# Query and key stacks in blocks of 256 tokens, scratch stores by part, two-tile preparation chunks, and step durations read from a trace

**Profiler page.** One profiled execution on the slowest core, in us unless ns is written; L12 is line 12 of the kernel. 1 busy time (PEld: TensorE's weight loads), 2 busy tenths in 40 slices (PEclk: granted clock), 3 DMA queues, 4 the chain that ended last, 5 costly groups with the idle time before them and its releaser, 6 DMA issues.

```text
span 669.3 us, 12585 instructions; the slowest of 8 cores (658.6 to 669.3 us)
## 1 busy us (share of the span) xinstructions
PE 593.3 (89%) x4808; PEld 290.9 (43%) x4808; DVE 456.8 (68%) x1122; ACT 401.5 (60%) x721; POOL 141.1 (21%) x383
## 2 busy tenths in 40 slices
PE   3679799999999998899899999989996999999955
PEld 3465334564454553442222223333432455545644
DVE  4248669889978538869599999886611876854344
ACT  3324556686768782557566786667785386545721
POOL 6324312203115204002010110120210354100010
PEclk9555979999989996889898999998997899965979
DMA  8672800000001630502300000000037314000000
GB/s 201 150 133 60 133 2 3 3 2 3 1 2 29 116 48 13 84 2 46 51 2 1 3 3 2 2 2 2 3 84 91 57 28 64 3 1 1 10 1 8
DMA packets 37320, 24.25 MB, mean 36 GB/s; under 512 B 6588, under 2 KB 36524, under 8 KB 37036
## 3 DMA queue, kind: packets, MB, share of 16 engines
q1 hardware_dynamic: 37260, 23.45, 19.6%
HBM read 14.10 MB, written 8.91 MB: 34 GB/s over the span
## 4 chain that ended last, share of the span: by engine, by line
PE 67%; DVE 14%; ACT 7%; DMA 5%; SPq 2%; issue 2%; POOL 2%; POOLq 0%; DVEq 0%; ACTq 0%
PE PS L844 17%; PE PS L823 14%; PE PS L800 10%; PE PS L947 10%; DVE NM L1092 9%; PE PS L780 4%; ACT EXPS L975 3%; PE PS L803 3%; PE PS L956 3%; DMA QS<-scratch_parts 3%; PE PS L867 2%; SPq L1466 1%; DMA QS<-CTS 1%; PE PS L813 1%; PE PS L914 1%
## 5 line engine op out<-in xcount | busy, mean ns | idle before, releaser
L975 ACT ACTIVATE EXPS<-PS 128x512 f32<-128x512 f32 x496 | 277.7, 600 | 147.9 <-PE PS L823 144.0
L1092 DVE TENSOR_REDUCE NM<-PS 128x1 f32<-128x512 f32 (+1 forms) x544 | 314.4, 632 | 48.3 <-PE PS L800 24.1
L823 PE MATMUL PS<-QS,KS 64*128 64x256 bf16 (+2 forms) x992 | 195.0, 286 | 18.6 <-ACT EXPS L975 7.1
L800 PE MATMUL PS<-KS,QS 64*128 64x512 bf16 (+1 forms) x544 | 170.7, 396 | 11.1 <-DMA QS<-scratch_parts 6.4
L844 PE MATMUL PS<-EXPS,V 128*32 128x256 f32 (+2 forms) x1984 | 164.9, 409 | 0.8 <-ACT EXPS L975 0.8
L823 PEld LDWEIGHTS PS<-QS,KS 64*128 64x128 bf16 x992 | 65.3, 97 | 158.6 <-issue 57.7
L947 PE MATMUL PS<-HID,W 128*128 128x256 f32 x228 | 72.6, 465 | 6.6 <-ACT HID L1060 4.0
L800 PEld LDWEIGHTS PS<-KS,QS 64*128 64x128 bf16 x544 | 45.7, 98 | 52.4 <-DVE NM L1092 16.7
L844 PEld LDWEIGHTS PS<-EXPS,V 128*32 128x32 f32 x1984 | 41.0, 111 | 51.4 <-issue 40.7
L1365 POOL TENSOR_SCALAR_AFFINE_SELECT EXPS<-EXPS 128x512 f32<-128x512 f32 x48 | 30.5, 637 | 138.1 <-ACT EXPS L975 116.9
L1379 POOL CAST CT<-NM 128x8 bf16<-128x8 f32 (+2 forms) x44 | 8.4, 191 | 232.8 <-DVE NM L1103 132.2
(11 more groups left out here) (116 smaller groups left out, 455.2 us busy)
## 6 DMA issues: line engine op xcount, KB each, us to landing
KS<-scratch_parts SPq DMA_DIRECT2D x16, 192.0 KB, 4.3
scratch_parts<-PARTS SPq DMA_DIRECT2D x30, 96.0 KB, 2.3
QS<-scratch_parts SPq DMA_DIRECT2D x14, 192.0 KB, 5.3
scratch_parts<-PARTS SPq DMA_DIRECT2D x36, 64.0 KB, 2.1
W<-weights SPq DMA_DIRECT2D x1, 2050.0 KB, 15.3
QS<-query_rows SPq DMA_DIRECT2D x6, 256.0 KB, 9.5
KS<-scratch_parts SPq DMA_DIRECT2D x4, 384.0 KB, 9.1
scratch_parts<-PARTS SPq DMA_DIRECT2D x6, 192.0 KB, 2.9
```

Source lines behind the costliest of these rows:

```text
L800: last = pe.matmul(to[:, 0:hi - lo], QS[rows_of(g), l % 2, place(g, j), a * P:(a + 1) * P], KS[rows_of(g), l % 2, place(g, j), lo:hi], sta ...
L823: last = pe.matmul(to[:, k * n * P:(k + 1) * n * P], KS[rows_of(g), l % 2, place(g, j + k), kt * P:(kt + 1) * P], QS[rows_of(g), l % 2, pl ...
L975: act.activation(exps(l, u, g, kt)[:, j:j + many, :], ring_bank(s, many * n).rearrange("p (j n) -> p j n", j=many), ACT.Exp).then_inc(sm[" ...
L1092: dve.tensor_reduce(NM[:, i % 2, (lo - k0 * P) // BANK, a - a0, j:j + 1], ring_bank(s, hi - lo), AXX, ALU.max, negate=True).then_inc(sm["v ...
```

**Starting point.**

- time of three runs, median (lowest to highest): 674.9 us (674.18 to 681.34)
- the profiled execution's own time: 671.03 us
- its span, slowest core: 669.3 us
- TensorE (PE) matmul busy: 593.3 us, 89% of the span
- VectorE (DVE) busy: 456.8 us, 68%
- ScalarE (ACT) busy: 401.5 us, 60%
- GpSimd (POOL) busy: 141.1 us, 21%
- DMA packets: 37320, of which 36524 under 2 KB
- moved by DMA: 24.25 MB

**Task.**

```python
x = x + 0.5 * ffn(layernorm(x), ...)      # layer 0
x = x + attn(layernorm(x), ...)           # layer 1
x = x + 0.5 * ffn(layernorm(x), ...)      # layer 2

# attn
q = (x @ Wq), k = repeat(x @ Wk, 4), v = repeat(x @ Wv, 4)     # 16 heads, 4 of keys
attn = softmax(q @ k.T * HD ** -0.5 + slope * (key - query))
return (attn @ v) @ Wo

# ffn
h = rms(x, n1_w)
q, k = rms(heads(h @ wq.T), qn_w), rms(heads(h @ wk.T), kn_w); v = heads(h @ wv.T)
ao = (softmax(causal(q @ k.T * HD ** -0.5)) @ v) @ wo.T;  ao[:, :, :32] = 0
x = x + ao;  xf = rms(x, n2_w)
wts = two largest of softmax(xf @ gate_w.T), normalized, zero elsewhere
o0 = gelu(xf @ e0_up.T) @ e0_down.T
o1 = silu(xf @ e1_w1.T) * (xf @ e1_w2.T) @ e1_down.T
o2 = gelu(gelu(gelu(xf @ e2_l1.T) @ e2_l2.T) @ e2_l3.T) @ e2_l4.T
o3 = gelu(gelu(xf @ e3_down.T) @ e3_up.T) @ e3_out.T
moe = wts[0] * o0 + wts[1] * o1 + wts[2] * o2 + wts[3] * o3;  moe[:, :, :32] = 0
return x + moe
```

**Change tried.** QS and KS are laid out by blocks of 256 tokens (128 for the queries of layer 2): block, head, token, where they were head, token. A stack's transfer then writes one contiguous run per partition and block, and reads one of scratch; scratch is [slot, row, token] for both halves of the heads together. The added rows come from the host in the same order. The assignment of parts to the six slots is permuted so that the slots of each part have one stride. A store of each part leaves when this part is split; there are three store issues per chunk and tensor, where there were six. Every preparation chunk and every output chunk has two tiles: PREP[0] had (4, 4), and DONE[1], which is also PREP[2], had (0, 4). A turn's transfer is issued once for each block. The durations in `all_steps` are replaced, the scheduler has a cost and a reluctance for TensorE's changes between value matmuls and others, and two per-layer urgencies that are zero. The urgencies by kind stay.

```diff
-QPART = (0, 0, 0, 1, 1, 2)
-KPART = (0, 1, 2, 0, 1, 0)
+QPART = (0, 0, 0, 1, 2, 1)
+KPART = (2, 1, 0, 0, 0, 1)
+def slots_of(w, part):
+    of = [s for s, p in enumerate((QPART, KPART)[w]) if p == part]
+    return slice(of[0], of[-1] + 1, of[1] - of[0] if len(of) > 1 else 1), len(of)
+Q_TOKENS = (PAIR, PAIR, P)
+QUERY_TILES = (T, T, PAIRS)
-DONE = {0: [(0, 2), (2, 2), (4, 2), (6, 2)], 1: [(0, 4), (4, 2), (6, 2)], 2: [(0, 2), (2, 2)]}
-PREP = {0: [(0, 2), (2, 2), (4, 4)], 1: DONE[0], 2: DONE[1]}
+DONE = {0: [(0, 2), (2, 2), (4, 2), (6, 2)], 1: [(0, 2), (2, 2), (4, 2), (6, 2)], 2: [(0, 2), (2, 2)]}
+PREP = {0: DONE[0], 1: DONE[0], 2: DONE[1]}
...
+SWITCH_RELUCTANCE = 1.0
-           ("load", "rows11"): 12.0, ("p_store",): 2.4, ("stack",): 4.0}
-ISSUE_US = 0.6
+           ("load", "rows11"): 12.0, ("p_store",): 2.4, ("stack",): 2.5}
+ISSUE_US = 0.65
+TO_VALUES = 0.09
+FROM_VALUES = 0.12
...
-            step(s, ("t", 0.015 + n / 2400 + 0.07 * tail, ps),
+            step(s, ("t", 0.01 + n / 2400 + 0.05 * tail, ps),
-            step(v, ("t", 0.04 + 0.92 * w / BANK, exps + ready + free + [value_chain, ("v", ("ones",))]))
+            step(v, ("t", 0.01 + 0.86 * w / BANK, exps + ready + free + [value_chain, ("v", ("ones",))]))
-        step(("out", l, u, g), ("t", 0.11 * na, [("s", ("evac", l, u, g))]),
+        step(("out", l, u, g), ("t", 0.1 + 0.125 * na, [("s", ("evac", l, u, g))]),
-            step(("p_store", l, c, w), ("d", ISSUE_US * 6, [("g", ("p_split", l, c, w, 3))]))
+            for part, split in enumerate((("s", 0), ("s", 2), ("g", 3))):
+                step(("p_store", l, c, w, part), ("d", ISSUE_US, [(split[0], ("p_split", l, c, w, split[1]))]))
-            step(("m_down", l, c, t), ("t", 1.55, [("s", ("m_gelu", l, c, k)) for k in range(3)]
+            step(("m_down", l, c, t), ("t", 1.83, [("s", ("m_gelu", l, c, k)) for k in range(3)]
...
-            op = max(can, key=lambda o: way[o] - RELUCTANCE * other[o])
-            load_us = TABLE_US * other[op]
+            turns = {o: e == "t" and (o[1][0] == "values") != valued for o in can}
+            op = max(can, key=lambda o: way[o] - RELUCTANCE * other[o] - SWITCH_RELUCTANCE * turns[o])
+            load_us = TABLE_US * other[op] + (FROM_VALUES if valued else TO_VALUES) * turns[op]
+            valued = op[1][0] == "values" if e == "t" else valued
...
-        QS = sb("QS", [P, 2, H // 2, S], BF16)
-        KS = sb("KS", [P, 2, H // 2, S], BF16)
+        QS = sb("QS", [P, 2, H // 2 * S], BF16)
+        KS = sb("KS", [P, 2, H // 2 * S], BF16)
+        def stack(tensor, rows, l, lo, n):
+            wide = Q_TOKENS[l] if tensor is QS else PAIR
+            blocks = tensor[rows, l % 2, :].rearrange("p (c m t) -> p c m t", m=H // 2, t=wide)
+            return blocks[:, lo * P // wide:max((lo + n) * P // wide, lo * P // wide + 1)], wide
+
+        def head_of_stack(tensor, g, l, j, lo, n):
+            blocks, wide = stack(tensor, rows_of(g), l, lo, n)
+            if n * P >= wide:
+                return blocks[:, :, place(g, j), :]
+            return blocks[:, 0, place(g, j), lo * P % wide:lo * P % wide + n * P]
...
-                        at = 0
-                        for part, times in ((0, 3), (1, 2), (2, 1)):
-                            for e in range(2):
-                                side = slice(HROWS * e, HROWS * (e + 1))
-                                parts = PARTS[side, w, 0:times, 0:n]
-                                if w == 0:
-                                    parts = PARTS[side, w, part, 0:n].unsqueeze(1).to_broadcast([HROWS, times, n])
-                                sp.dma_start(SCR[l, c, w][e, at:at + times].rearrange("s p t -> p s t"), parts)\
-                                    .then_inc(sm[f"d_scratch{l}{c}"], 16)
-                            at += times
+                        slots, times = slots_of(w, part)
+                        sp.dma_start(SCR[l, c, w][slots].rearrange("s p t -> p s t"),
+                                     PARTS[:, w, part, 0:n].unsqueeze(1).to_broadcast([P, times, n]))\
+                            .then_inc(sm[f"d_scratch{l}{c}"], 16)
...
-                                sp.dma_start(to[at:at + EXTRA, l % 2, :, lo * P:(lo + n) * P],
-                                             SCR[l, c, w][e].rearrange("s (d m) t -> (s d) m t", d=HD)).then_inc(done, 16)
+                                to = stack((QS, KS)[w], slice(at, at + EXTRA), l, lo, n)[0]
+                                sp.dma_start(to.rearrange("p c m t -> p (c m t)"),
+                                             SCR[l, c, w].rearrange("s (e d m) t -> e d s (m t)", e=2, d=HD)[e]).then_inc(done, 16)
...
-                        sp.dma_start(QS[at:at + rows, l % 2, places(g), a0 * P:(a0 + na) * P],
-                                     CTS[0:4 * rows, i % 2, 0:na * P]).then_inc(sm[f"d_max{i % 2}"], 16)
+                        blocks, wide = stack(QS, slice(at, at + rows), l, a0, na)
+                        for b in range(na * P // wide):
+                            sp.dma_start(blocks[:, b, places(g), :], CTS[0:4 * rows, i % 2, b * wide:(b + 1) * wide])\
+                                .then_inc(sm[f"d_max{i % 2}"], 16)
```

More of the change, by code:

```diff
@@ L37 @@
 PAIRS = T // 2
+PAIR = 2 * P
 LAYERS = 3
@@ L117, in additive_rows @@
                 query[2, MASK_ROW + i, :, i * P:(i + 1) * P] = 1.0
-    return key, query[:, :, ROWS_HEADS, :]
+    key = np.repeat(key.reshape(NEXTRA, T // 2, 1, PAIR), H // 2, axis=2).reshape(NEXTRA, H // 2 * S)
+    query = query[:, :, ROWS_HEADS, :].reshape(LAYERS, NEXTRA, 2, H // 2, S)
+    rows = np.zeros((LAYERS, 2, NEXTRA, H // 2 * S), np.float32)
+    for l in range(LAYERS):
+        wide = Q_TOKENS[l]
+        blocks = query[l, ..., 0:QUERY_TILES[l] * P].reshape(NEXTRA, 2, H // 2, -1, wide).transpose(1, 0, 3, 2, 4)
+        rows[l, ..., 0:QUERY_TILES[l] * P * H // 2] = blocks.reshape(2, NEXTRA, -1)
+    return key, rows
 def columns(parts):
@@ L334, in all_steps @@
         step(("load", name), ("d", ISSUE_US, []))
-    step(("draw",), ("g", 2.5, []))
+    step(("draw",), ("g", 4.5, []))
     step(("ones",), ("v", 0.8, []))
     step(("w_early",), ("v", 0.4, [("d", ("load", n)) for n in ("vectors", "w_early")]))
-    step(("w_late",), ("v", 0.75, [("d", ("load", n)) for n in ("vectors", "w_late")]))
+    step(("w_late",), ("v", 0.97, [("d", ("load", n)) for n in ("vectors", "w_late")]))
     late = ("v", ("w_late",))
@@ L359, in all_steps @@
         pre = [("v", 0.1, maxed)] if two_banks(l, u) or part is not None else []
-        step(split, *pre, ("g", 1.15, maxed + [("t", ("turn",) + SEQ[i - 1])] * (i > 0)))
+        step(split, *pre, ("g", 1.25, maxed + [("t", ("turn",) + SEQ[i - 1])] * (i > 0)))
         back = [("t", s) for s in last_scores(l, u - 1, g)] if part == 1 else []
-        step(("turn", l, u, g), ("t", 0.06 * na, [("g", split)]),
+        step(("turn", l, u, g), ("t", 0.1 + 0.055 * na, [("g", split)]),
              ("v", 0.07 + 0.07 * na, [("d", ("turn",) + two)] if two else []),
-             ("d", ISSUE_US, back))
+             ("d", ISSUE_US * (na * P // Q_TOKENS[l]), back))
         for kt, lo, n in pieces(l, u):
@@ L368, in all_steps @@
             for s in score_steps(l, u, g, kt):
-                step(s, ("t", 0.015 + s[6] * max(w, 64) / 2400, [("d", ("turn", l, u, g)), score_chain]),
+                step(s, ("t", 0.01 + s[6] * w / 2400, [("d", ("turn", l, u, g)), score_chain]),
                      ("s", 0.06 + s[6] * w / 1180, [("t", ("values",) + old)] if old else []))
@@ L388, in all_steps @@
             free.append(("v", ("out",) + two))
-        step(("out", l, u, g), ("t", 0.11 * na, [("s", ("evac", l, u, g))]),
-             ("v", (0.3 + 0.05 * na) if part != 1 else 1.4, free))
+        step(("out", l, u, g), ("t", 0.1 + 0.125 * na, [("s", ("evac", l, u, g))]),
+             ("v", 0.3 + 0.05 * na if part is None else (0.3, 1.4)[part], free))
     for l, c in PREP_CHUNKS:
@@ L400, in all_steps @@
         weighed = ("v", ("w_early",)) if ffn else late
-        step(("p_stats", l, c), ("v", 0.1 + 0.3 * n, over), ("g", 1.6, [("g", ("draw",))]))
+        step(("p_stats", l, c), ("v", 0.1 + 0.3 * n, over), ("g", 2.0, [("g", ("draw",))]))
         step(("p_norm", l, c), ("v", 0.255 * n, [("g", ("p_stats", l, c)), old and ("t", ("p_turn",) + old)]))
-        step(("p_turn", l, c), ("t", 0.11 * n, [("v", ("p_norm", l, c)), ("g", ("draw",))]),
+        step(("p_turn", l, c), ("t", 0.1 + 0.14 * n, [("v", ("p_norm", l, c)), ("g", ("draw",))]),
              ("s", 0.07 + 0.42 * f, [old and ("t", (k,) + old + w) for k, w in (("p_qk", (0,)), ("p_qk", (1,)), ("p_v", ()))]))
         for w in range(2):
-            step(("p_qk", l, c, w), ("t", 0.86 * fq[w], [("s", ("p_turn", l, c)), weighed]),
+            step(("p_qk", l, c, w), ("t", 0.1 + 0.95 * fq[w], [("s", ("p_turn", l, c)), weighed]),
                  ("s", 0.07 + 0.42 * fq[w], [old and ("g", ("p_split",) + old + (w, 1))]))
```

(45 more changed lines are left out.)

29 lines of the change are left out of this document (16 added, 13 removed).

**Estimate beforehand.** TensorE was taken to bound the kernel, busy for 593.3 of 669.3 us. Gains of 10, 4, 3 and 9 us make 26; with 5 taken off for costs, 674.9 less 21 is 654 us, range 636 to 671.

**Outcome.** Run time went down by 4.1%.

The change took 648.93 us (median of 4 runs, 645.81 to 653.41), the kernel before 675.0 us: a ratio of 0.9593 with a 95% interval of 0.9493 to 0.9693, 26.1 us less. The forecast was 654 us in 636 to 671.

The account below looks back on a forecast made before the run.

Parts of the forecast that it names:

- Holes where scores wait for stacks are TensorE's: Scores wait for queries and keys to return as stacks; closing these holes gains 26 us together, most reaching the end.
- 10 us off the start: Start of the kernel, 20.35 to 43.63 us: about 10 us off the 23.28 before the first scores.
- the line of store issues: At the start: issues of about 0.6 us each from 20.35 us, beginning only once the last part is split.
- 4 us off a turn's transfer at 75.78: A tiny turn at 75.78 us waits 8.50 us while stacks and loads fill the queues; 4 us off.
- 3 us off a stack near 321 us: A stack transfer near 321 us takes 5.76 us; about 3 us off.
- 9 us off the border to layer 2: Before layer 2 a stack transfer takes 12.20 us, ending at 515.87; 9 us off it with its stores.
- 5 us off for the costs: 5 us taken off the gain for two-tile chunks, one more turn transfer, the newly planned order, and VectorE's pace after 331.
- The way to the other side: From 100 to 500 us, 5% more, some 20 us, with 13 of 26 gained: about 682; slower by over 1%: 0.09.
- the sum of 21 us: Whole kernel: 26 us gained at the holes with 5 us taken off for costs; 674.9 less 21 is 654.

Follow-up runs that it names:

- run 20: Not a label: "in that run 20 us" means 20 us within the run of the change's order of work with old stores and stacks, 720.37 us.

**Why the forecast of 654 us was right, and where its steps were not.**

All parts of the change in one table, ratios to the kernel before:

| data path | durations | chunks | ratio |
|---|---|---|---|
| new | old | old | 0.9716 (0.9665 to 0.9766) |
| old | new | old | 1.0093 (1.0056 to 1.0130) |
| old | old | new | 0.9992 (0.9959 to 1.0026) |
| old | new | new | 0.9885 (0.9845 to 0.9925) |
| new | old | new | 0.9956 (0.9929 to 0.9983) |
| new | new | old | about 0.933, two runs |
| new | new | new | 0.9593 (0.9493 to 0.9693) |

**The main cause is the data path**: stacks held in blocks of 256 tokens and stores that leave by part. It alone took the kernel from 672.78 to 653.15 us, 0.028 of the 0.041 that the whole change gains, and it is the only part that gains alone. The order of work of the change, carried out with the old stores and stacks, took 720.37 us instead of 648.93, with TensorE waiting 27.5 us for query stacks instead of 3.8. With the order held like this, early stores account for about 21 us and the rest of the data path for about 54. The new durations are needed beside it: with the old ones the whole change gains only 0.004.

- **Holes where scores wait for stacks are TensorE's, and most of closing them reaches the end.** Right at the layer borders. From 500 to 520 us TensorE was busy for 13.86 us at a granted clock of 0.80 (the mean share of 2.4 GHz; TensorE runs at this or at half of it), and after the change for 20.00 us at 1.00; the first group of layer 2 ended 28.6 us earlier, the core 23.9. But these waits are small: on the slowest core those of TensorE for query stacks and for turns (the small transfers that lay the maxima into them) sum to 11.5 us before and 4.1 after, so they alone could not give 26 us.
- **10 us off the start.** Wrong: the first scores came 2.7 us earlier (43.63 to 40.95), and the first unit ended at 75.4 us where it had ended at 76.0. The forecast took the line of store issues for what set the start. That stretch did shrink, from the first chunk's last split to the first scores, by 12 us (20.22 to 43.57 before, 30.06 to 40.95 after), but the split itself came 9.8 us later. In the change's chain the fourth pair of input tiles, 17.00 us on its way behind rows and weights, releases VectorE's statistics at 23.50, and only behind them in VectorE's order stands the root of the first chunk (24.41). Taking this delay away does not help, though. With the two-tile chunks taken back out of the change the last split ended at 19.78 us, and the first scores still came at 40.57: the stores, all issued by 20.36, landed only at 31.07, right behind the loads of weights and rows issued before them (28.59). So the traces point to the bulk loads ahead of the stores on SyncE as what the forecast left out; no run puts them off, so this is argued and not shown.
- **4 us off a turn's transfer at 75.78.** Right in size: 8.50 to 4.54 us, and TensorE's wait for it went from 5.1 us to 0.3. But by the end of layer 0 nothing of it was left (254.0 us against 253.4).
- **3 us off a stack near 321 us, at the start of layer 1.** About right for the hole, too small for the border: from the end of layer 0 to the end of layer 1's first unit the kernel gained about 10 us, 4.3 of them idle time (11.1 to 6.8) and 5.9 matmul time (85.8 to 79.9), at a mean clock of 0.92 instead of 0.85. The chain has no stack there any more.
- **9 us off the border to layer 2.** Too small by half. From the third unit of layer 1 to the first group of layer 2 the lead grew from 10.9 to 28.6 us, about 18. What was left out is the clock: the forecast counted only holes. Between these two points TensorE's idle time fell by 6.8 us (7.1 to 0.3) and its matmul time by 13.3 (71.5 to 58.2), at a mean clock of 1.00 instead of 0.86. The orders of work differ there, but with the order held the same shows: the old data path under the change's order has 11.6 us idle and 72.6 us of matmuls in this stretch, at 0.77. A stack that lands late costs its hole and matmuls at 1.2 GHz: in that run 20 us with TensorE busy for 10.93 are followed by 20 us with 19.96 busy at a granted clock of 0.54. The Trainium skill, "TensorE: Matmul & The Clock Gate", Part 1, says that "the default state is throttled, and activity releases the throttle"; the low clock behind the idle stretch agrees. Not each slow stretch has such a hole: from 540 to 560 us the change has 0.72 with TensorE busy for 18.92 of 20 us, and what brought that about stays open.
- **5 us off for the costs: more and smaller chunks, and an order planned anew.** The direction was right and each size wrong. The chunks cost about 20 us: without them the change took 628.43 and 627.11 us, in two runs. The new durations cost 6 us alone (ratio 1.0093), but beside the new data path and the old chunks they bring about 25 (from 653.15 to about 628). The order of the change pays only when stacks land soon; with the old stores and stacks it took 720.37 us. That it starts work closer to the landing of a stack is likely, since its plan counts 2.5 us for a landing instead of 4.0, but no run changed this alone. That the sum of 21 us came near the 26 measured is in part luck: a start that gave nothing and chunks that cost more stood against borders, a clock and an order that gave more.
- **The way to the other side: an order that fits worse, with ScalarE and VectorE releasing TensorE later in the long middle, about 682 us.** Not what happened. The new durations on the kernel before did make it slower, 679.33 us, but not in this way: TensorE's idle time fell by 4.1 us, its matmul time rose by 14.0, and the loss lies at the start and in the last part of layer 2.

The transfers themselves did what the layout promised: the queue moved nearly the same bytes (23.45 and 23.18 MB) in 26000 packets for 37260, and took 13.7% instead of 19.6% of the engines' time. The Trainium skill, "DMA: Bandwidth & Descriptors", Rules for kernel authors, advises to coalesce many small transfers into one large one. The stores agree: under the same order of work, stores of 96, 64 and 32 KB landed in a median of 2.3, 2.1 and 1.9 us, and in the change half as many of 192, 128 and 64 KB in 2.3, 2.2 and 1.8.

What is not shown: why two-tile chunks cost 16 to 20 us beside the new data path (0.9716 to 0.9956, about 0.933 to 0.9593), nothing on the kernel before, and gain 14 us beside the new durations alone (1.0093 to 0.9885). With both other parts the difference lies in matmul time (579.1 against 560.8 us busy), and most of it arises in layer 2: at its first group the kernel with larger chunks leads the change by 4 us, at the end by 20. From the end of layer 2's first unit on, the change has 91.7 us of matmuls at a clock of 0.83, the kernel with larger chunks 77.0 at 0.96, and the idle time is nearly the same (17.6 and 16.3). Any change of a duration or a chunk also changes the whole order of work, so single parts of this table carry some of that order's chance.

**What to carry to other kernels.**

Price a late transfer by the hole that it leaves on TensorE and by the matmuls that then run at half clock; with the order of work held, the old stores and stacks cost 35 us of the first and 33 of the second. Look at what stands ahead of a transfer in its queue before pricing a quicker issue: here early stores landed behind the bulk loads. Check a clock of 1.00 early in a profile against the time of the matmuls. Test a new data path and a new schedule each alone and with the order of work held: here the durations alone lost, the data path alone gained 0.028, and both together without the smaller chunks gained about 0.067. A part that comes bundled with a gain may still cost: check it by taking it out, even when the trace seems to speak for it.

**What was not expected of the hardware.**

The loads that SyncE issues at the start landed in the order in which they were issued, on the slowest core of both kernels. An input load of 128 KB took 3.34 us as the second pair of tiles of the kernel before, issued at 2.73 us with little ahead of it. In the change the fourth pair, issued at 6.48 behind 256 KB loads of rows and the 2050 KB of weights, took 17.00 us and landed 1.4 us after the weights. From 6 to 24 us the hardware queue was full (its packets took 102.6% of 16 engines' time).

Issuing a store took SyncE a median of 0.61 us before, where it covers 64 partitions, and 0.39 us in the change, where it covers 128.
